# Position, bias and class rows of a patch embedding as a product ahead of the patch blocks

## The edit

One-hot selections of rows and the 39 rows to be added (37 positions, the bias, the class token) become two small arrays, one for tiles 0, 2 and 4 at partitions 0 to 38, one for tiles 1 and 3 at partitions 64 to 102. A product of 39 rows for each tile opens its accumulation in PSUM, ahead of the patch blocks. ScalarE issues these two loads and then the six loads of the weights, SyncE the six of the patches; the three loads of position, bias and class rows are gone, with VectorE's work on them. VectorE takes the statistics from PSUM, and ScalarE then copies each tile from PSUM to `h`. The warming products ahead of the embedding are five in place of seven, one of them on the fifth tile's bank, and those behind it eight in place of nine.

```diff
+        even_rows = scratch[0:TK, 0:2 * P + 80 + D]
+        odd_rows = scratch[64:64 + TK, 0:2 * P + D]
...
         def _(sp):
             for k in range(KP):
                 sp.dma_start(patches[:, k, :], A["patchesT"][k]).then_inc(patch_in[k], 16)
-                sp.dma_start(wtok[:, k, :], A["W_tok"][k]).then_inc(patch_in[k], 16)
-                if k == 2:
-                    sp.dma_start(pos_rows, A["pos_rows"]).then_inc(pos_in, 16)
-                if k == 3:
-                    sp.dma_start(cls_b, A["cls_b"]).then_inc(pos_in, 16)
-                    sp.dma_start(is_cls, A["is_cls"]).then_inc(pos_in, 16)
...
+                if l == 0:
+                    keep_embedded(NTILE - 1)
                 act.wait_ge(var_ready, 2 * l + 2)
...
+            act.dma_start(even_rows, A["even_rows"]).then_inc(pos_in, 16)
+            act.dma_start(odd_rows, A["odd_rows"]).then_inc(pos_in, 16)
+            for k in range(KP):
+                act.dma_start(wtok[:, k, :], A["W_tok"][k]).then_inc(patch_in[k], 16)
+
+            def keep_embedded(t):
+                act.wait_ge(stats0_done, STATS0 + t + 1)
+                nc.scalar.copy(h[:, t, :], PS[:, t, 0:D]).then_inc(kept0, 1)
+
+            for t in range(NTILE - 1):
+                keep_embedded(t)
+            act.wait_ge(kept0, POS_IN + NTILE - 1)
             layernorm(0)
...
+                if l == 0:
+                    dve.wait_ge(kept0, POS_IN + 2)
                 for t in (0, 1):
                     normalize(t)
...
-            step(nc.vector.memset(inp3[:, :], 0.0))
-            link(nc.vector.memset(h[:, NTILE - 1, :], 0.0))
-            dve.wait_ge(pos_in, 48)
-            for j in range(2):
-                for t in range(NTILE):
-                    r = slice(0, ROWS[t])
-                    step(nc.vector.scalar_tensor_tensor(h[r, t, :], cls_b[r, j, :], is_cls[r, j, t:t + 1],
-                                                        h[r, t, :] if j else pos_rows[r, t, :], ALU.mult, ALU.add))
-                settle()
-            def add_embedding(t):
-                dve.wait_ge(embed_mm, t + 1)
-                link(nc.vector.tensor_tensor(h[0:ROWS[t], t, :], PS[0:ROWS[t], t, 0:D], h[0:ROWS[t], t, :], ALU.add))
+            link(nc.vector.memset(inp3[:, :], 0.0))
...
+            def first_stats(t):
+                dve.wait_ge(embed_mm, t + 1)
+                nc.vector.bn_stats(stats[:, t, :], PS[:, t, 0:D]).then_inc(stats0_done, 1)
+
             for t in range(NTILE - 1):
-                add_embedding(t)
-                stats_of(t)
-            layernorm(0, lambda: stats_of(NTILE - 1), lambda: add_embedding(NTILE - 1))
+                first_stats(t)
+            dve.wait_ge(stats0_done, STATS0 + NTILE - 1)
+            layernorm(0, lambda: dve.wait_ge(stats0_done, STATS0 + NTILE), lambda: first_stats(NTILE - 1))
...
             pe.wait_ge(dve_zeroed, 1)
-            keep_busy(7, 7)
+            keep_busy(4, 1)
+            keep_busy(7, 4)
+            pe.wait_ge(pos_in, POS_IN)
+            for t in range(NTILE):
+                rows = (even_rows, odd_rows)[t % 2]
+                at = (t // 2) * P
+                width = 2 * P + (80, 0)[t % 2]
+                mm(PS[0:ROWS[t], t, 0:D], rows[:, at:at + ROWS[t]], rows[:, width:width + D], start=True, stop=False)
 
             def embed(k, t):
-                return mm(PS[0:ROWS[t], t, 0:D], patches[:, k, t * P:t * P + ROWS[t]], wtok[:, k, :], start=k == 0, stop=k == KP - 1)
+                return mm(PS[0:ROWS[t], t, 0:D], patches[:, k, t * P:t * P + ROWS[t]], wtok[:, k, :], start=False, stop=k == KP - 1)
...
-            keep_busy(7, 9)
+            keep_busy(7, 8)
+            pe.wait_ge(kept0, POS_IN + NTILE - 1)
             transpose_xn(0, range(NTILE - 1), 3)
+            pe.wait_ge(kept0, POS_IN + NTILE)
```

More of the change, by code:

```diff
@@ L30 @@
 RMS_EPS = 1e-6
+TK = T + 2
 NH, HD, RD = 16, 16, 32
@@ L166, in vit_tower @@
         wtok = w0dn[:, 0, 0:KP, :]
-        pos_rows = scratch[:, 0:NTILE * D].rearrange("p (t d) -> p t d", t=NTILE)
-        cls_b = scratch[:, NTILE * D:(NTILE + 2) * D].rearrange("p (j d) -> p j d", j=2)
-        is_cls = scratch[:, (NTILE + 2) * D:(NTILE + 2) * D + 2 * NTILE].rearrange("p (j t) -> p j t", j=2)
+        even_rows = scratch[0:TK, 0:2 * P + 80 + D]
+        odd_rows = scratch[64:64 + TK, 0:2 * P + D]
         (qk, vpad, OT, kvn, qc, wkac, rt) = views(
@@ L419, in xn_landed @@
                 eng.wait_ge(xn_ready, 3 * l + (3 if t == NTILE - 1 else t + 1))
+        POS_IN, STATS0 = 32, 32
+        kept0, stats0_done = pos_in, patch_in[4]
         def normed_from(l, t):
@@ L1016, in normalize_last @@
                     link(nc.vector.reciprocal(rstd[:, b:NTILE], std[:, b:NTILE]))
+                    if l == 0:
+                        dve.wait_ge(kept0, POS_IN + NTILE)
                     normalize(NTILE - 1)
@@ L2339, in shape_constants @@
     early, middle = ((np.arange(NPAD) < n).astype(f).reshape(NTILE, P).T for n in (FIRST, MIDDLE))
-    return dict(is_cls=np.stack([at > 0, at == 0], 1).astype(f), validb=valid.astype(bf), upto=np.triu(np.ones((NR1, NR1), f)),
+    return dict(validb=valid.astype(bf), upto=np.triu(np.ones((NR1, NR1), f)),
                 early_b=np.stack([valid, early, middle], 2).astype(bf),
@@ L2380 @@
     at = np.minimum(np.arange(NPAD), NT - 1) % T
-    a["pos_rows"] = I["L0_tok_pos_embed"][0][at].reshape(NTILE, P, D).transpose(1, 0, 2)
-    a["cls_b"] = np.broadcast_to(np.stack([I["L0_tok_b"], I["L0_tok_cls_token"][0, 0]]), (P, 2, D))
+    added = np.concatenate([I["L0_tok_pos_embed"][0], I["L0_tok_b"][None], I["L0_tok_cls_token"][0]])
+    takes = np.concatenate([np.eye(T)[:, at], (at > 0)[None], (at == 0)[None]]).astype(np.float32)[:, :NT].copy()
+    a["even_rows"] = np.concatenate([takes[:, 0:P], takes[:, 2 * P:3 * P], takes[:, 4 * P:NT], added], 1)
+    a["odd_rows"] = np.concatenate([takes[:, P:2 * P], takes[:, 3 * P:4 * P], added], 1)
     a["wkv"] = rows_first(I["L0_attn_W_kv"])
```

## The program it belongs to

```python
proj = jnp.einsum('bnd,ed->bne', patches, W) + b
cls = jnp.broadcast_to(cls_token, (B, 1, cls_token.shape[-1]))
out = jnp.concatenate([cls, proj], axis=1) + pos_embed
...
m = jnp.mean(x, axis=axis, keepdims=True)
v = jnp.var(x, axis=axis, keepdims=True)
return (x - m) / jnp.sqrt(v + eps)
```

## Baseline

| | |
|---|---|
| time, median of 3 runs | 402.2 us (402.15 to 402.52) |
| the profiled execution: its own time, its span | 401.0 us, 399.3 us |
| granted TensorE clock, mean over the span | 0.994 |
| TensorE busy | 378.8 us (95%) |
| VectorE busy | 245.9 us (62%) |
| ScalarE busy | 145.5 us (36%) |
| GpSimd busy | 148.7 us (37%) |

### Profiler output for the unedited kernel

One profiled execution on the slowest core, in us unless ns is written; L12 is line 12 of the kernel. 1 busy time (PEld: TensorE's weight loads), 2 busy tenths in 40 slices (PEclk: granted clock), 3 DMA queues, 4 the chain that ended last, 5 costly groups with the idle time before them and its releaser, 6 DMA issues. The chain is left out here.

```text
span 399.3 us, 8240 instructions
## 1 busy us (share of the span) xinstructions
PE 378.8 (95%) x2711; PEld 298.2 (75%) x2711; DVE 245.9 (62%) x636; ACT 145.5 (36%) x367; POOL 148.7 (37%) x124
## 2 busy tenths in 40 slices
PE   8999988889999999999999999889999999999994
PEld 5777657667779999999886476556766886788863
DVE  1849968856851112221356999996878766666546
ACT  1052487865311111122207965552501133332310
POOL 3005445530067100100570189990000276755640
PEclk9999999998999999999999999999999999999999
DMA  8656491001069778783342154420104878987563
GB/s 275 202 138 186 136 382 66 3 2 64 0 234 401 272 245 292 270 271 145 95 135 86 43 161 121 124 68 0 62 20 111 257 201 206 259 198 185 108 150 128
DMA packets 32464, 62.88 MB, mean 157 GB/s; under 512 B 6606, under 2 KB 20285, under 8 KB 30125
## 3 DMA queue, kind: packets, MB, share of 16 engines
q1 hardware_dynamic: 26861, 51.14, 39.2%
q0 software_dynamic: 5280, 11.03, 11.7%
q10 hardware_dynamic: 288, 0.26, 0.2%
HBM read 49.80 MB, written 12.63 MB: 156 GB/s over the span
## 5 line engine op out<-in xcount | busy, mean ns | idle before, releaser
L2139 PE MATMUL PS<-xT,w1s 128*128 128x384 f32 (+2 forms) x192 | 53.0, 417 | 0.1
L2139 PEld LDWEIGHTS PS<-xT,w1s 128*128 128x128 f32 x192 | 33.1, 190 | 12.2 <-issue 0.5
L681 POOL DMA_INDIRECT scratch<-xg,idx_nxt x18 | 17.9, 996 | 61.4 <-DVE idx_nxt L1569 41.1
L2047 PE MATMUL PS<-scratch,ident 128*128 128x384 f32 (+1 forms) x136 | 37.4, 420 | 0.0
L1984 PE MATMUL PS<-scratch,w0dn 128*128 128x144 f32 (+1 forms) x256 | 37.0, 298 | 0.0
L1973 PE MATMUL PS<-scratch,w0up 128*128 128x144 f32 (+1 forms) x256 | 36.6, 296 | 0.0
L851 ACT ACTIVATE scratch<-PS 128x288 f32<-128x288 f32 (+1 forms) x32 | 13.8, 430 | 60.6 <-PE PS L1973 60.6
L1984 PEld LDWEIGHTS PS<-scratch,w0dn 128*128 128x128 f32 x256 | 34.7, 190 | 0.2
L1973 PEld LDWEIGHTS PS<-scratch,w0up 128*128 128x128 f32 x256 | 34.7, 190 | 0.2 <-DVE scratch L1268 0.2
L1400 DVE TENSOR_TENSOR_SCAN scratch<-scratch,PS 128x592 f32<-128x592 f32 x25 | 32.7, 1364 | 0.7 <-PE PS L2067 0.7
L2047 PEld LDWEIGHTS PS<-scratch,ident 128*128 128x128 f32 x136 | 24.2, 190 | 10.7
(11 more groups left out here) (347 smaller groups left out, 750.4 us busy)
## 6 DMA issues: line engine op xcount, KB each, us to landing
w0dn<-in_w0dn SPq DMA_DIRECT2D x9, 1024.0 KB, 5.5
w0up<-in_w0up SPq DMA_DIRECT2D x9, 1024.0 KB, 6.0
w0dn<-in_w SPq DMA_DIRECT2D x16, 384.0 KB, 4.0
scratch<-rows_c SPq DMA_DIRECT2D x14, 296.0 KB, 3.3
w1s<-in_w SPq DMA_DIRECT2D x14, 256.0 KB, 3.4
by_expert<-zeros SPq DMA_DIRECT2D x1, 1920.0 KB, 11.4
w1s<-in_w SPq DMA_DIRECT2D x14, 128.0 KB, 3.9
w0up<-in_patchesT SPq DMA_DIRECT2D x6, 296.0 KB, 4.1
```

The source lines that it names most:

```text
L681: nc.gpsimd.indirect_dma_start(xe1[:, half, q, :], None, xg, bass.IndirectOffsetOnAxis(ap=idx_nxt[:, q:q + 1], axis=0)).then_inc(xe1_in[q] ...
L2047: last = mm(PS[:, 4 + 2 * c + p, 0:width], ident[:, :], src[:, c0:c0 + width], start=start, stop=True, skip_group_check=True)
L2139: last = mm(PS[:, (2 * n if bank is None else bank) + j, 0:width], w1s[:, s, w:w + F1], xT[:, c, c0:c0 + width], start=c == 0, stop=c == 1)
```

## A guess before measuring

TensorE, with its patch product, was taken as the bound. Terms of 1.3 - 0.4 - 0.4 plus 0.2 us gave 0.7 us more, a forecast of 402.9 us, between 401.7 and 404.4 us.

## On the chip

The kernel now needs 1.7% more time.

| | before | after |
|---|---|---|
| time, median | 402.2 us | 408.0 us |
| ratio to before, 95% interval | | 1.0171 (1.0131 to 1.0211) |
| the profiled execution: its own time, its span | 401.0 us, 399.3 us | 412.0 us, 410.3 us |
| end of the patch product | 17.80 us | 24.31 us |
| first product of the attention, behind the first layer norm and its transposes | 21.90 us | 29.20 us |

The kernel became 5.8 us slower, outside the range given. The execution of after that was profiled has a stretch from 230 to 250 us at a granted clock of 0.75 and 0.73, and its 412.0 us lie 4 us above the median; only its start is used here.

What follows compares the result with a forecast made beforehand.

Steps and rivals of the forecast that it cites:

- The row loads: Start of the kernel: issued first by ScalarE and smaller, they should be there at about 3.9 us, 0.4 us sooner.
- The five row products: Added on TensorE's path: ten instructions using two halves of the array in turn, put at 1.3 us more.
- the slow start: First products on TensorE: they fall in the time when it still runs slowly, put at 0.2 us more.
- The overlap of the two halves: Row products on TensorE: 1.3 us with two halves at work, against 2.2 us for ten instructions in a row.
- An idle TensorE that stays slow: Risk on TensorE, outside the sum: it would make the kernel 404 us or more; no chance of its own.
- A table load ahead of the square root: Risk on ScalarE, outside the sum: it would make the kernel 404 us or more; no chance of its own.
- Removing the addition: VectorE, between the last products and the statistics: one addition of 0.41 us gone, about 0.4 us less.
- VectorE's 4 us of embedding sums: VectorE's work on the embedding: taken to be off the path, so removing it was to bring nothing.

## Review

### Why the prediction was wrong

The measured outcome has this main cause: TensorE's embedding product ended 6.5 us later (24.31 against 17.80 us), because the row loads that now stand ahead of it came late and because the shortened warm-up left its first instructions at half pace; a second table load of ScalarE added 1.3 us. With the loads put back on SyncE, rows first, the square root's table loaded early and seven warming products as before, the changed kernel took 402.07 us beside 401.96 us of the kernel before. Point by point:

- The row loads were to be there at about 3.9 us, 0.4 us sooner than the old start. This step failed. They were waited for until 6.19 us, 1.92 us later than the old start. The prediction took a load's 2.8 us from a kernel in which one queue issued loads one after the other; here two queues had rows, patches and weights in flight together, and what was needed first landed later: the rows at 6.19 us, and the first weights at about 7.4 us (issued at 1.90 us, 5.5 us on the way) instead of 4.1 us. With one queue and the rows first the rows had landed by 3.56 us. Whether ScalarE's queue is also slower by itself was not tried. The Trainium skill, "Trainium Kernel Development and Optimization", section Key Constraints, says that loads issued from several engines run on the same 16 DMA engines and interleave, and that issuing from several only saves issue time. The trace agrees: the patch loads were all issued by 3.75 us, and until 6.19 us both queues moved data, 0.90 and 0.28 MB.
- The five row products were to cost 1.3 us, and the slow start 0.2 us. The overlap of the two halves was sized well: at the higher pace the row products took 1.49 us. The term for the slow start failed. As the kernel ran them the row products took 2.86 us, and the patch products behind them 15.26 us instead of 13.22 us: 3.4 us for the pace, or 3.1 us beside the old kernel's own slow start (13.53 us), where 0.2 us was set. With ten more warming products alone the kernel took 405.1 us.
- An idle TensorE that stays slow was named as a risk, with the wrong cause. With the loads early TensorE didn't idle, and was slow all the same (2.85 and 14.90 us); with two warming products added to that, it took 1.85 and 13.22 us. The old kernel with five warming products instead of seven was slow too (15.10 us), without any row product. What the slow ones share is the two warming products taken away.
- A table load ahead of the square root was named as a risk and left out of the sum, and it came: 1.28 us, all of it on the path. One square root ahead of the copies brought 1.29 us back in the trace. The kernel before began ScalarE's work with a square root; after, a copy comes first, and a second load followed ahead of the square root. The Trainium skill, "ScalarE: Activation LUTs", section Table sets: the hidden batching unit, says that cheap functions such as copy are in every set while square root and exponential anchor sets of their own. The traces fit: with the square root first, the one load at 5.92 us served the copies as well, and no load stood ahead of the square root at 24.38 us.
- Removing the addition was to bring 0.4 us. It brought 0.50 us against the first trace of before (3.60 us instead of 4.10 us from the end of the patch product to the attention's first product, table load aside).
- VectorE's 4 us of embedding sums were put off the path, at nothing. This failed too, in the other direction. A second trace of the old kernel has those sums late by the load that they wait for: from the end of the patch product to the attention's first product it took 5.14 us instead of 4.10 us, 1.0 us more, and as the patch product was 0.3 us longer too, the attention's first product came 1.37 us later, in an execution of 401.23 us, close to the median. So in such an execution the change takes away another 1.0 us, and the 7.30 us of the two first traces shrink to 29.20 - 23.27 = 5.93 us, near the 5.8 us of the times.

The sum as measured against that second trace: start 6.19 - 4.28 = +1.91 us, rows +2.86 us, patch product 15.26 - 13.85 = +1.41 us, and from its end to the attention 4.89 us instead of 5.14 us (23.27 - 18.13), -0.25 us, the table load of 1.28 us included. Mended as above the change still gains nothing: the row products' 1.85 us about use up the 1.54 us by which the steps behind the patch product became shorter (3.60 instead of 5.14 us) and the 0.63 us by which the patch product did (13.22 instead of 13.85 us).

### What to carry to other kernels

Loads that are issued side by side shared the way here, and the first data came late, although a second engine issued them; what is needed first is better issued first and alone. Where work is put ahead of a function with a table of its own, see which table is loaded for the first operation. And when a trace shows work that is thought off the path ending 0.03 us ahead of the step that needs it, it has no slack: a second execution may show it on the path.

### What the runs showed of the hardware that was not expected

TensorE ran instructions of 256 columns at 0.43 us instead of 0.22 us while the granted clock in the same rows stood at 1.00: the low pace at the start is seen in counts and durations only. It lasted until about 13.0 us in the changed kernel, where products over all rows began at 9.05 us, and until about 8 us in the old kernel with five warming products, where they began at 4.22 us. Two warming products made the embedding products 2.7 us shorter in the changed kernel with early loads (2.85 + 14.90 us with five, 1.85 + 13.22 us with seven) and began them 0.85 us later (4.41 instead of 3.56 us); in the old kernel's time they were worth nothing (402.11 us with five, 401.97 us with seven), since VectorE's sums held up the layer norm by about as much. Whether seven would have been enough with the loads as late as the change has them was not tried; fifteen were.
